# One tile in fifty-two of a graph gather: single-row transfers of the sync engine in place of an indirect gather

### What does this kernel compute?

```python
h = jnp.maximum(_layernorm(x, axis=-1), 0.0)
...
q = h @ Wq.T
k = h @ Wk.T
v = h @ Wv.T
scores = jnp.sum(q[dst] * k[src], axis=1) / jnp.sqrt(jnp.asarray(d, h.dtype))
max_per_dst = jax.ops.segment_max(scores, dst, num_segments=N)
exp = jnp.exp(jnp.clip(scores - max_per_dst[dst], -50.0, 50.0))
sum_per_dst = jax.ops.segment_sum(exp, dst, num_segments=N)
alpha = exp / (sum_per_dst[dst] + 1e-09)
...
agg = jax.ops.segment_sum(v[src] * alpha[:, None], dst, num_segments=N)
return jax.nn.relu(agg @ Wp.T + bp + h)
```

### Which lines change?

In the groups of ring slot 3 (every fourth group, 31 of 124) GpSimd leaves out tile 12. Its 128 rows go to `lone_rows`, of two halves used in turn. For each such group the sync engine transfers the 128 indices of the tile to one partition, loads them to its registers 16 at a time, and issues one transfer of 512 bytes for each row, 32 after each of a round's four source loads. TensorE waits for the lone rows ahead of the turn that has tile 12 in it. The first source loads, which stood ahead of any wait for `h_table`, now stand behind that wait. The loops over rounds of four groups become loops over two rounds.

```diff
+ROW_SLOT = 3
+ROW_TILE = 12
+LOADS = 16
...
-        GATHER = 16 * J
+        GATHER = [16 * (J - 1 if i == ROW_SLOT else J) for i in range(RING)]
+        LONE_GATHER = 16 * P
+        ROUNDS = G // RING
...
-            for g in range(RING):
-                load_sources(group_sources(g), g, [])
-            with sp.Fori(1, G // RING - 1) as k:
+            def load_lone_sources(source, half):
+                with nc.allow_non_contiguous_dma(reason="one index of each partition, for the row addresses"):
+                    sp.dma_start(lone_srcs[:, half], source[:, ROW_TILE:ROW_TILE + 1].rearrange("p o -> o p")) \
+                        .then_inc(lone_srcs_loaded[half], 16)
+
+            def gather_lone_rows(half, quarter):
+                for first in range(quarter * P // RING, (quarter + 1) * P // RING, LOADS):
+                    _, nodes = nc.values_load_multi_w_load_instructions(
+                        lone_srcs[0:1, half, first:first + LOADS], engines=(mybir.EngineType.SP,), min_val=0, max_val=N - 1,
+                        skip_runtime_bounds_check_because="node indices of the graph, as for the indirect gathers")
+                    for p, node in enumerate(nodes):
+                        sp.dma_start(lone_rows[first + p:first + p + 1, half, :], h_table[bass.ds(node, 1), :]) \
+                            .then_inc(lone_gathered[half], 16)
+
+            def load_round(k, half, rounds, last=False):
+                sp.wait_ge(lone_srcs_loaded[half], (rounds + 1) * 16)
                 for i in range(RING):
-                    load_sources(group_sources(k * RING + i), i, [(gathered[i], k * GATHER)])
...
+                    source = last_sources if last and i == RING - 1 else group_sources(k * RING + i)
+                    load_sources(source, i, [(gathered[i], k * GATHER[i])])
+                    if i == 0:
+                        wait_if(sp, agg_ready, (k - 1) * RING)
+                        sp.sem_inc(lone_turn, 1)
+                    gather_lone_rows(half, i)
+
...
+            load_lone_sources(group_sources(ROW_SLOT), 0)
+            load_lone_sources(group_sources(RING + ROW_SLOT), 1)
+            sp.wait_ge(h2_stored, 16 * CHUNKS)
+            load_round(0, 0, 0)
+            with sp.Fori(0, (ROUNDS - 3) // 2) as h:
+                load_lone_sources(group_sources(h * 2 * RING + (2 * RING + ROW_SLOT)), 0)
+                load_round(h * 2 + 1, 1, h)
+                load_lone_sources(group_sources(h * 2 * RING + (3 * RING + ROW_SLOT)), 1)
+                load_round(h * 2 + 2, 0, h + 1)
+            load_lone_sources(last_sources, 0)
+            load_round(ROUNDS - 2, 1, ROUNDS // 2 - 1)
+            load_round(ROUNDS - 1, 0, ROUNDS // 2, last=True)
...
                 for j in range(J):
+                    if slot == ROW_SLOT and j == ROW_TILE:
+                        continue
                     pool.indirect_dma_start(
...
+            def row_tile(rows_slot, half, j):
+                if rows_slot == ROW_SLOT and j == ROW_TILE:
+                    return lone_rows[:, half, :]
+                return rows[:, rows_slot, j, :]
...
                 for q in turns:
-
+                    if rows_slot == ROW_SLOT and ROW_TILE in TURNS[q]:
+                        pe.wait_ge(lone_gathered[half], lone_times * LONE_GATHER)
                     wait_if(pe, rowsT_ready, m * 4 + q)
```

More of the change, by code:

```diff
@@ L150, in build @@
             for i in range(4))
+        lone_rows = work[:, J * P + 4 * J * W:J * P + 4 * J * W + 2 * D].rearrange("p (s d) -> p s d", d=D)
+        lone_srcs = work[0:1, J * P + 4 * J * W + 2 * D:J * P + 4 * J * W + 4 * D].bitcast(I32) \
+            .rearrange("p (s d) -> p s d", d=D)
         onehot = sb("onehot", [P, 2, J, W])
@@ L285, in build @@
         gather_turn = sem("gather_turn")
+        lone_srcs_loaded = [sem(f"lone_srcs_loaded{i}") for i in range(2)]
+        lone_gathered = [sem(f"lone_gathered{i}") for i in range(2)]
+        lone_turn = sem("lone_turn")
         gathered = [sem(f"gathered{i}") for i in range(RING)]
@@ L322, in build @@
         out_stored = [sem(f"out_stored{i}") for i in range(2)]
-        GATHER = 16 * J
+        GATHER = [16 * (J - 1 if i == ROW_SLOT else J) for i in range(RING)]
+        LONE_GATHER = 16 * P
+        ROUNDS = G // RING
+        assert ROUNDS % 2 == 1
         WIDE = G
@@ L392, in load_sources @@
                 sp.dma_start(srcs[:, slot], source).then_inc(srcs_loaded[slot], 16)
-            for g in range(RING):
-                load_sources(group_sources(g), g, [])
-            with sp.Fori(1, G // RING - 1) as k:
-                for i in range(RING):
-                    load_sources(group_sources(k * RING + i), i, [(gathered[i], k * GATHER)])
-            for g in range(G - RING, G - 1):
-                load_sources(group_sources(g), g % RING, [(gathered[g % RING], g // RING * GATHER)])
@@ L401, in _ @@
-            last_sources = src[LAST:E].rearrange("(p j) -> p j", j=J)
-            load_sources(last_sources, (G - 1) % RING, [(gathered[(G - 1) % RING], (G // RING - 1) * GATHER)])
+            def load_lone_sources(source, half):
+                with nc.allow_non_contiguous_dma(reason="one index of each partition, for the row addresses"):
+                    sp.dma_start(lone_srcs[:, half], source[:, ROW_TILE:ROW_TILE + 1].rearrange("p o -> o p")) \
+                        .then_inc(lone_srcs_loaded[half], 16)
@@ L403, in _ @@
+            load_lone_sources(last_sources, 0)
+            load_round(ROUNDS - 2, 1, ROUNDS // 2 - 1)
+            load_round(ROUNDS - 1, 0, ROUNDS // 2, last=True)
             with sp.If(wide > 0):
                 with sp.Fori(0, G - 1) as g:
-                    load_sources(group_sources(g), 0, [(gathered[0], (g + G // RING) * GATHER)])
-                load_sources(last_sources, 0, [(gathered[0], (G - 1 + G // RING) * GATHER)])
+                    load_sources(group_sources(g), 0, [(gathered[0], (g + G // RING) * GATHER[0])])
+                load_sources(last_sources, 0, [(gathered[0], (G - 1 + G // RING) * GATHER[0])])
@@ L661, in _, with turn_rows @@
             TURNS = [range(0, 4), range(4, 7), range(7, 10), range(10, 13)]
-            def turn_rows(rows_slot, gathers, m, turns):
+            def row_tile(rows_slot, half, j):
+                if rows_slot == ROW_SLOT and j == ROW_TILE:
+                    return lone_rows[:, half, :]
+                return rows[:, rows_slot, j, :]
+            def turn_rows(rows_slot, times, m, turns, half=0, lone_times=0):
                 if turns[0] == 0:
-                    pe.wait_ge(gathered[rows_slot], gathers)
+                    pe.wait_ge(gathered[rows_slot], times * GATHER[rows_slot])
                 for q in turns:
+                    if rows_slot == ROW_SLOT and ROW_TILE in TURNS[q]:
+                        pe.wait_ge(lone_gathered[half], lone_times * LONE_GATHER)
                     wait_if(pe, rowsT_ready, m * 4 + q)
                     for a, j in enumerate(TURNS[q]):
-                        mm = pe.transpose(pA[:, 0, a * P:(a + 1) * P], rows[:, rows_slot, j, :], ident[:, :])
+                        mm = pe.transpose(pA[:, 0, a * P:(a + 1) * P], row_tile(rows_slot, half, j), ident[:, :])
                     mm.then_inc(rows_turned, 1)
@@ L696, in spread_top, with aggregate @@
                     .then_inc(top_spread, 1)
-            def aggregate(rows_slot, n, tiles):
+            def aggregate(rows_slot, n, tiles, half=0):
                 if tiles[0] == 0:
@@ L703, in aggregate @@
                 for j in tiles:
-                    mm = pe.matmul(agg_ps, rows[:, rows_slot, j, :], probs[:, j, :],
+                    mm = pe.matmul(agg_ps, row_tile(rows_slot, half, j), probs[:, j, :],
                                    start=(j == 0), stop=(j == J - 1))
@@ L709, in _, with edge_step @@
             ALL = range(J)
-            def edge_step(i, g, next_gathers, first=False, last=False):
+            def edge_step(i, g, times, half, lone_times, first=False, last=False):
                 def turn_next(q):
                     if not last:
-                        turn_rows((i + 1) % RING, next_gathers, g + 1, (q,))
+                        turn_rows((i + 1) % RING, times + (1 if i == RING - 1 else 0), g + 1, (q,), half, lone_times)
                 def aggregate_previous(tiles):
                     if not first:
-                        aggregate((i - 1) % RING, g - 1, tiles)
+                        aggregate((i - 1) % RING, g - 1, tiles, half if i > 0 else 1 - half)
                 scores(i % 2, load_base(pe, g), g, g, 2)
@@ L732, in edge_step, with ring_round @@
                 aggregate_previous(range(9, J))
[L734 to L737, removed]
+            def ring_round(k, half, lone_times, first=False, last=False):
                 for i in range(RING):
[L739 to L742, removed]
+                    edge_step(i, k * RING + i, k + 1, half, lone_times, first=first and i == 0, last=last and i == RING - 1)
```

(10 more changed lines are left out.)

### What did one profiled run look like?

One profiled execution on the slowest core, in us unless ns is written; L12 is line 12 of the kernel. 1 busy time (PEld: TensorE's weight loads), 2 busy tenths in 40 slices (PEclk: granted clock), 3 DMA queues, 4 the chain that ended last, 5 costly groups with the idle time before them and its releaser, 6 DMA issues.

```text
span 2775.3 us, 40106 instructions
## 1 busy us (share of the span) xinstructions
PE 2336.7 (84%) x12275; PEld 2205.1 (79%) x12276; DVE 1434.3 (52%) x2294; ACT 631.6 (23%) x1445; POOL 1612.0 (58%) x1675
## 2 busy tenths in 40 slices
PE   2899999754888888888888888888888888888885
PEld 2788888632888888888888888888888888888885
DVE  3666666583444445444544444454445444444443
ACT  1511111262222222222222222222222222222221
POOL 1000000264777777777777777777777777777732
PEclk7999999875555555555555555555555555555555
DMA  7566666311222222222222222222222222222213
GB/s 151 199 232 224 221 227 222 112 32 45 53 53 53 53 53 53 53 52 53 52 53 53 53 53 53 53 52 53 52 53 53 53 52 53 52 53 52 53 34 83
DMA packets 129309, 226.65 MB, mean 82 GB/s; under 512 B 61856, under 2 KB 87621, under 8 KB 129285
## 3 DMA queue, kind: packets, MB, share of 16 engines
q0 software_dynamic: 51584, 105.75, 14.5%
q1 hardware_dynamic: 77701, 120.60, 14.1%
HBM read 219.83 MB, written 6.40 MB: 82 GB/s over the span
## 4 chain that ended last, share of the span: by engine, by line
POOL 49%; issue 22%; PE 17%; DMA 6%; ACT 3%; DVE 2%; SPq 1%; ACTq 0%; POOLq 0%; DVEq 0%
POOL rows L489 48%; PE pB L555 12%; DMA rows<-h_table,srcs 3%; DMA X<-in_x_dram 2%; DMA rows<-h_table 2%; PE pA L671 1%; PE pD L704 1%; PE pA L565 1%; PE pD L578 1%; ACT onehot L810 1%; ACT onehot L839 1%; ACT onehot L799 0%; ACT rows L925 0%; PE pA L564 0%; PE pC L572 0%
## 5 line engine op out<-in xcount | busy, mean ns | idle before, releaser
L489 POOL DMA_INDIRECT rows<-h_table,srcs x1612 | 1523.0, 945 | 516.0 <-issue 516.0
L704 PEld LDWEIGHTS pD<-work,rows 128*128 128x128 f32 x3224 | 748.3, 334 | 6.7 <-DVE work L1300 1.3
L704 PE MATMUL pD<-work,rows 128*128 128x56 f32 x3224 | 731.3, 402 | 1.1 <-DVE work L1300 1.1
L671 PE MATMUL pA<-ident,rows 128*128 128x128 f32 x1612 | 462.9, 431 | 258.3 <-DMA rows<-h_table,srcs 255.2
L970 ACT ACTIVATE work<-pA 128x512 f32<-128x512 f32 x496 | 256.3, 517 | 1583.5 <-PE pA L671 1583.5
L671 PEld LDWEIGHTS pA<-ident,rows 128*128 128x128 f32 x1612 | 316.0, 239 | 294.2 <-issue 257.8
L555 PE MATMUL pB<-rows,work 128*56 128x128 f32 x3224 | 382.8, 277 | 6.1 <-DVE work L1074 5.8
L555 PEld LDWEIGHTS pB<-rows,work 128*56 128x56 f32 x3224 | 352.3, 131 | 22.6 <-issue 11.0
L679 PE MATMUL pB<-QK,work 128*128 x1612 | 356.7, 420 | 0.7 <-ACT work L970 0.7
L679 PE MATMUL pC<-QK,work 128*128 x1612 | 356.8, 420 | 0.7 <-ACT work L970 0.7
L679 PEld LDWEIGHTS pC<-QK,work 128*128 128x128 f32 x1612 | 351.3, 333 | 1.1 <-issue 1.1
(11 more groups left out here) (149 smaller groups left out, 1684.3 us busy)
## 6 DMA issues: line engine op xcount, KB each, us to landing
rows<-in_edge_attr_dram SPq DMA_DIRECT2D x124, 832.0 KB, 4.4
rows<-h_table,srcs POOLq DMA_INDIRECT x1612
X<-in_x_dram SPq DMA_DIRECT2D x1, 3125.0 KB
h_table<-rows SPq DMA_DIRECT2D x10, 312.5 KB
rows<-h_table SPq DMA_DIRECT2D x10, 312.5 KB
out_dram<-rows SPq DMA_DIRECT2D x10, 312.5 KB
srcs<-in_src_dram SPq DMA_DIRECT2D x124, 6.5 KB, 1.6
QK<-in_dst_dram SPq DMA_DIRECT2D x1, 799.5 KB, 12.7
```

Of the source, the lines that this page charges most:

```text
L489: pool.indirect_dma_start(out=rows[:, slot, j, :], out_offset=None, in_=h_table, in_offset=bass.IndirectOffsetOnAxis(ap=srcs[:, slot, j:j ...
L671: mm = pe.transpose(pA[:, 0, a * P:(a + 1) * P], rows[:, rows_slot, j, :], ident[:, :])
L704: mm = pe.matmul(agg_ps, rows[:, rows_slot, j, :], probs[:, j, :], start=(j == 0), stop=(j == J - 1))
```

### What were the times without the change?

| | before |
|---|---|
| time, median of 3 runs | 2776.96 us (2776.71 to 2777.97) |
| profiled execution, its own time | 2777.18 us |
| its span | 2775.3 us |
| TensorE matmul / weight load busy | 84% / 79% |
| VectorE busy | 52% |
| ScalarE busy | 23% |
| GpSimd busy | 58% of the span; 302.49 us of the 400 from 1400 to 1800 us |
| mean granted TensorE clock | 0.596; 0.50 from 1400 to 1800 us |
| chain of work that ended last | GpSimd 49% (its gathers 48%), issue 22%, TensorE 17%, DMA 6% |

### What was predicted before the run?

The sync engine was taken to pace the edge stage: 65.2 us a round plus address fetches, about 74.5, so 8.7 x 31 = 270 us more than before; predicted 3040 us, range 2736 to 3300.

### Faster or slower?

Change in run time: +4.7%.

| | before | after |
|---|---|---|
| time, median | 2777.21 us (2776.71 to 2777.97) | 2906.47 us (2906.45 to 2907.01) |
| ratio, 95% interval | 1 | 1.0466 [1.0448, 1.0484] |
| span of the profiled execution | 2775.3 us | 2904.9 us |
| TensorE busy, in us | 2336.7 | 2336.4 |
| TensorE's wait for gathered rows | 255.2 us | 385.3 us |

The median of before is over four runs here, with the profiled one. The change costs 129 us, and all of it lies in the edge stage of the second layer: the last stage begins 130 us later and takes what it took. Of these 130 us, 1.8 come at the start of the stage: the first gather starts at 654.52 us in place of 652.68, as the first source loads now wait for `h_table`. TensorE does the same work at the same clock; its wait for gathered rows is 130 us longer.

A forecast was written before the change was run, and what follows sets the result against it.

The forecast's parts named there:

- GpSimd bounds the edge stage, and 31 gathers less are worth 39 us: Edge stage: GpSimd sets the pace at 65.8 us per four groups; removing 31 gathers at 1.265 us each saves 39 us.
- TensorE has slack, and doesn't come to bind: Edge stage: TensorE waits 255.2 us for gathered rows, about 2.1 us per group; the saving doesn't use that up.
- The sync engine's round takes more than GpSimd's, so it paces the kernel: Edge stage: sync engine needs about 74.5 us a round against GpSimd's 65.8; GpSimd and TensorE wait for it.
- A round takes 74.5 us, 270 us more in all: Sync engine's edge-stage round: 65.2 us before address fetches, about 74.5 with them; 8.7 x 31 = 270 us more.
- The prediction's sum: Sync engine's round: rows 62.7, source loads 1.9, index transfer 0.6, together 65.2 us, plus 6 to 13 for address fetches.
- the price of a row: Sync engine, each single-row transfer: 0.28 us issue plus 0.21 until the next, 0.49 us; 128 of them 62.7 us a round.
- Fetching the addresses costs 6 to 13 us a round: Sync engine: loading 128 addresses from memory, estimated at a quarter to a half of the 0.21 us gap each.
- Slower, by a margin of 8.7 us a round: Edge stage: sync engine's round exceeds GpSimd's by 8.7 us, over 31 rounds; chance of slower by over 0.2%: 0.58.
- The way to the other side: Sync engine: cheaper row issue and address arithmetic keep its round under 64 us, giving 2738 us; chance of faster 0.38.

### Why the direction was right and the size was wrong

The main cause of the measured outcome: the sync engine needs 69.65 us to issue a round (four groups) of register-addressed rows, more than the 65.0 us in which GpSimd fetched all 52 tiles of a round before. With 112 rows in place of 128 the kernel took 2742.43 us, 1.3% less than before, and with all 128 transfers at fixed addresses, without the register loads, 2742.02 us; so it is the sync engine's instruction rate that costs 129 us, and not the transfers.

- *GpSimd bounds the edge stage, and 31 gathers less are worth 39 us.* Right: with the addresses fixed, where the sync engine was fast enough, the kernel gained 37 us. The pace was taken a little too slow, 65.8 us for a round from the page's totals, which include the first wait; between gathers in the steady stretch it is 65.0.
- *TensorE has slack, and doesn't come to bind.* Right: its wait for gathered rows fell to 220.8 us with fixed addresses and was still far from zero.
- *The sync engine's round takes more than GpSimd's, so it paces the kernel.* Right, and shown by the two runs just named; but the terms that made it so were in part not those of the prediction, as said below.
- *A round takes 74.5 us, 270 us more in all.* Wrong: 69.65 us in the loop, 129 us in all. (The prediction's sum gives 2777 + 270 = 3047 us; it put down 3040.) The term that was mis-sized is the price of a row, 0.49 us, taken from transfers near the end that cover 125 partitions. A single row took 0.23 us to issue in place of 0.28, and its register work 0.18 in place of 0.21: 0.41 us, 128 x 0.08 = 10 us a round too much.
- *Fetching the addresses costs 6 to 13 us a round.* The size was right, with luck, as it was an estimate without a measured load behind it: 8 loads of 16 registers, 1.23 us each, are 9.8 us.
- *Nothing was said of the loop.* Going back to its start cost 4.8 to 5.2 us once in two rounds, and register addresses of the source loads some tenths of a microsecond more. With the sync engine's loop written out the kernel took 2817.87 us; so the loop, with the register addresses that it brings, accounts for some 90 of the 129 us, and the straight code alone for the other 39. This missed term, 2.4 us and more a round, hid part of the error in the row's price.
- *Slower, by a margin of 8.7 us a round.* The direction came out right in part by luck. With the row at its measured 0.41 us and the other terms as they were, the prediction's sum is 128 x 0.41 = 52.5 for the rows, 1.9 for the source loads, 0.6 for the index transfer and 9.8 for the register loads, together 64.8 us, just under the 65.0 that GpSimd took before: no loss. What put the sync engine over that line is what the sum had at nothing: small steps around the loads and transfers, 1.6 us a round (66.4 measured with the loop written out), and the loop, another 3.3.
- *The way to the other side was a row cheaper than 0.28 and 0.21 us.* Both were cheaper, and the round still didn't come under the 63.7 us that GpSimd takes for 51 gathers: written out it took 66.4.

That the sync engine shows up as late source indices, not as late rows, comes from the order of its program, where each group's indices stand behind 32 rows. Loading them earlier wasn't tried. As the engine's timeline shows no wait in a round, its rate would probably bound the stage all the same, with the rows late in place of the indices; that is argued and not shown.

### What carries over to other kernels?

Work moved to an idle engine must fit into that engine's share of the period, counted in instructions: issue, address arithmetic, register loads, and the way back of the loop. When it doesn't fit, the loss is the whole excess in every period, and it flips to a gain as soon as it does: here 16 rows of 128 less, and a way back of the loop that became cheaper with them, made the difference between 4.7% slower and 1.3% faster. Price a new instruction by the nearest one of the same shape; a transfer over 125 partitions overstated a single row by a fifth.

### What did the runs show of the hardware that was not expected?

Going back to the start of a long loop cost the sync engine 4.8 to 5.2 us in each of the 13 returns of the kernel after, as two pauses without a wait around an instruction of 0.08 us; the return at 1410.21 us has pauses of 2.40 and 1.98 us. In each of these 26 pauses the trace has one packet of 8 KB on a queue of instructions (q14), here from 1411.27 to 1411.73 and from 1413.37 to 1413.83 us. The DMA view of the kernel after counts them, first for 1410.4 to 1412.8 us, then for 1412.88 to 1414.86 (packets, MB, share):

```profile
q14 instruction: 1, 0.01, 1.2%
```

```profile
q14 instruction: 1, 0.01, 1.4%
```

Written out, the same work had no such pause, though its instructions had to be fetched too: the queue moved 108 packets written out and 143 with the loop (11 in the kernel before). So most packets cost the engine nothing that can be seen, and those behind a jump back hold it up. The Trainium skill, page "Runtime: NRT & Kernel Launch", section "Instruction fetch mechanics", says that prefetch is sequential and that a taken branch to code outside of the small window that is held must first fetch it. These runs agree, with 4.8 to 5.2 us for a loop of 256 register-addressed rows.

The price isn't fixed: it was 2.9 to 3.2 us in the kernel with 112 rows a round (1456.61 to 1459.51) and with fixed addresses (1438.67 to 1441.53). There a return has one pause and one packet in place of two. Why it is two in one kernel and one in another stays open, and the fetch was not varied apart from the loop.

A register-addressed transfer of one row took 0.23 us to issue, and a load of 16 registers 1.23 us, 0.08 us a register.
